# A two-layer graph network with an eigendecomposition: one masking operation for two in the Householder steps below 128, and the weights' sums in another order

### What is the reference?

```python
def reference(x, adj, W1, W2, W3, V1, b1, V2, b2):   # x (64, 256, 256), adj (256, 256), all float32
    # layer 0: three graph convolutions with the weighting adj * adj
    h = maximum(layernorm(x), 0.0)
    conv = lambda x, W: einsum('nm,bmh->bnh', adj * adj, einsum('bnf,fh->bnh', x, W))
    x = x + conv(relu(conv(relu(conv(h, W1)), W2)), W3)
    # layer 1: through the eigenvectors of the normalised Laplacian
    h = maximum(layernorm(x), 0.0)
    L_norm = D^-1/2 (D - adj) D^-1/2, D = diag(deg)
    _, U = eigh(L_norm)                                # 256 x 256
    agg = einsum('mn,bnd->bmd', U.T, h)
    out = relu(agg @ V1 + b1) @ V2 + b2
    return x + einsum('nm,bmd->bnd', U, out)
```

### What was edited?

In the steps below 127 the next column under the diagonal (`x_next`) is formed by one `tensor_tensor` over both blocks, with a copy of the mask `below` that lies in PSUM (`under`, written once in the setup), where there were two `tensor_scalar` with the mask in SBUF. The `memset` of the row's head is gone; ScalarE's square begins one column further right instead. GpSimd makes the eight sums of the second layer's weights two a step in steps 0 to 3, in the order of the products that use them (they were made four a step in steps 0 and 1), and the sums of the third in steps 4 and 5 (they were made in steps 2 and 3). TensorE waits for each of these sums at the first product that reads it, in every pair, where it waited once a pair for all eight.

```diff
@@ -177,6 +177,7 @@
         p_turn = (ps[0], ps[2])
         ring = ps[4:8]
         p2 = [ps[0:4], ps[4:8]]
+        under = ps[3][:, :].rearrange("p (a n) -> p a n", a=NB)
         edge, edge_signed = ps[3][:, 0:N], ps[3][:, N:2 * N]
         top_mass, crossing = (ps[1][:, NB * 16 * i:NB * 16 * i + NB * 16].rearrange("p (a m) -> p a m", a=NB) for i in range(2))
         top, sides, keep_sign, flips = (ps[1][:, N + NB * i:N + NB * i + NB] for i in range(4))
@@ -221,7 +222,7 @@
 
         def columns(k0):
 
-            return max(k0, P) if k0 + 1 >= P else k0
+            return max(k0, P) if k0 + 1 >= P else k0 + 1
 
 
 
@@ -320,7 +321,7 @@
                     "P5": (backT[:, :, :], h2[:, 3, :, :])}[p][half]
 
 
-        S_TURNS = [(n, half) for half in range(2) for n in (1, 2, 3, 4)]
+        S_TURNS = [(n, half) for n in (1, 2, 4, 3) for half in range(2)]
         ADDS = [(name, half) for name in ("C12", "C22", "C11") for half in range(2)]
         LAST_OF = {"C12": "P3", "C22": "P7", "C11": "P2"}
         ONTO = {"P6": "P1", "P3": "P5", "P7": "P6", "P4": "P7"}
@@ -409,8 +410,8 @@
             late = [[e[1:] for e in es if e[0] > s * tau + 2.2] for s, es in enumerate(by_slot)]
             return early, late, pool_turns
 
-        for first, last, steps, _ in GROUPS:
-            assert last - first == 1 or steps % 2 == 0
+        for (first, last, steps, _), k0 in zip(GROUPS, FIRST_STEP):
+            assert last - first == 1 or steps % 2 == 0 and k0 + 1 >= P
 
         @block.sync
         def _(sp):
@@ -533,7 +534,7 @@
                 a, b, op = {1: (lower[0], lower[1], ALU.add), 2: (weight_sum(half, 1), upper[0], ALU.subtract),
                             3: (upper[0], lower[0], ALU.subtract), 4: (upper[1], weight_sum(half, 2), ALU.subtract)}[n]
                 if n > 1:
-                    pool.wait_ge(sums_ready, 4 * half + n - 1)
+                    pool.wait_ge(sums_ready, S_TURNS.index(({2: 1, 3: 1, 4: 2}[n], half)) + 1)
                 pool.tensor_tensor(weight_sum(half, n), a, b, op).then_inc(sums_ready, 1)
 
             def sum_of_w3(n, half):
@@ -611,11 +612,11 @@
                     if isinstance(t, int) and t == 0:
                         if s == 0:
                             pool.wait_ge(load_w, 16 * 6)
-                        for n, half in S_TURNS[4 * s:4 * s + 4]:
+                        for n, half in S_TURNS[2 * s:2 * s + 2]:
                             sum_of_weights(n, half)
-                        if 2 <= s < 4:
+                        if 4 <= s < 6:
                             for n in range(1, 5):
-                                sum_of_w3(n, s - 2)
+                                sum_of_w3(n, s - 4)
                     for kind, n in pool_turns[s]:
                         in_turn(t, kind, n)
                 for j in range(2):
@@ -1009,10 +1010,7 @@
                 done(17)
                 at(second_update(1))
                 dve.wait_ge(col_ready, k + 2)
-                for b in range(NB):
-                    ins = dve.tensor_scalar(x_next[:, b:b + 1], col[:, b:b + 1], below[:, b, here:here + 1], None, ALU.mult)
-                at(ins)
-                at(dve.memset(head, 0.0), HOUSE - 20)
+                at(dve.tensor_tensor(x_next, col[:, :], under[:, :, here], ALU.mult), HOUSE - 19)
 
             def householder_one(k, p_here, p_last):
 
@@ -1078,6 +1076,7 @@
             link(dve.memset(xr[:, :], 0.0))
             for p_here in p_turn:
                 link(dve.memset(at_row(p_here, 4), 0.0))
+            link(dve.tensor_copy(under, below[:, :, :]))
             link(dve.tensor_tensor(at_row(p_turn[1], 3), A[:, :, 0], below[:, :, 0], ALU.mult))
             dve.wait_ge(house_v, 1)
             dve.tensor_copy(col[:, :], A[:, :, 0]).then_inc(col_ready, 1)
@@ -1527,8 +1526,8 @@
                     pe.wait_ge(turn_s, 4 * pair + {"P5": 1, "P6": 2, "P7": 3, "P4": 4}[stage])
                 if (stage, j) == ("P1", 0):
                     pe.wait_ge(load_w, 16 * 6)
-                if (stage, j) == ("P5", 0):
-                    pe.wait_ge(sums_ready, len(S_TURNS))
+                if stage in ("P5", "P6", "P7", "P3"):
+                    pe.wait_ge(sums_ready, S_TURNS.index(({"P5": 1, "P6": 2, "P7": 3, "P3": 4}[stage], j)) + 1)
                 if (stage, j) == ("G1", 0):
                     pe.wait_ge(fin, len(FINS) * pair + len(FINS))
                 if (stage, j) == ("G2", 0):
```

### What did one profiled run look like?

How to read it: one execution, slowest core, us unless ns; L and a number is a source line. 1 busy time by engine, 2 the same in 40 slices (tenths; PEclk the granted TensorE clock), 3 DMA queues, 4 the chain that set the end, 5 groups by cost and what they waited for, 6 DMA issues and landing times.

```text
span 2261.1 us, 47549 instructions
## 1 busy us (share of the span) xinstructions
PE 2238.3 (99%) x12586; PEld 1905.3 (84%) x12586; DVE 1932.7 (85%) x10818; ACT 1151.1 (51%) x2901; POOL 1159.6 (51%) x1889
## 2 busy tenths in 40 slices
PE   8999999999999999999999999999999999999999
PEld 5777888888888888888888888888888888889998
DVE  7999999999888888888777778989999997547776
ACT  5555555555555555555555544444444444344554
POOL 6455555545555555555555557544555554343332
PEclk9999999999999999999999999999999999999999
DMA  3000000000000000000000000000000001024443
GB/s 105 29 29 29 16 24 29 29 29 20 29 29 29 29 29 19 19 28 28 28 28 28 28 29 20 29 29 19 24 25 28 28 28 38 19 80 132 135 132 107
DMA packets 90031, 90.14 MB, mean 40 GB/s; under 512 B 5376, under 2 KB 89088, under 8 KB 89856
## 3 DMA queue, kind: packets, MB, share of 16 engines
q1 hardware_dynamic: 89856, 88.23, 12.2%
HBM read 54.66 MB, written 33.55 MB: 39 GB/s over the span
## 4 chain that ended last, share of the span: by engine, by line
PE 91%; DVE 7%; ACT 1%; issue 1%; POOL 0%; DVEq 0%; ACTq 0%; POOLq 0%
PE ps L1550 74%; PE ps L1740 10%; PE ps L1472 3%; PE ps L1750 1%; DVE A L961 1%; PE ps L1683 1%; DVE A L965 1%; ACT squares L709 1%; DVE prods L998 1%; DVE xrow_sb L970 1%; ACT root_s L711 0%; DVE ps L1013 0%; DVE sc L979 0%; DVE sc L982 0%; DVE qcol L984 0%
## 5 line engine op out<-in xcount | busy, mean ns | idle before, releaser
L501 POOL COPY Eb<-sc 128x1 f32<-128x1 f32 (+1 forms) x254 | 46.7, 184 | 451.6 <-DVE v L986 231.9
L1550 PE MATMUL ps<-agg2T,w 128*128 128x256 f32 x1024 | 239.2, 379 | 0.0
L1550 PE MATMUL ps<-hid2T,xin 128*128 128x256 f32 x1024 | 236.1, 379 | 0.7 <-ACT h2T L754 0.7
L1550 PE MATMUL ps<-weightT,hid 128*128 128x256 f32 x1024 | 236.7, 379 | 0.0
L1550 PE MATMUL ps<-w,aggT 128*128 128x512 f32 x512 | 231.7, 592 | 0.0
L1550 PEld LDWEIGHTS ps<-weightT,hid 128*128 128x128 f32 x1024 | 189.5, 191 | 36.7 <-issue 14.3
L1550 PEld LDWEIGHTS ps<-hid2T,xin 128*128 128x128 f32 x1024 | 189.0, 190 | 26.2 <-ACT h2T L754 1.1
L1550 PEld LDWEIGHTS ps<-agg2T,w 128*128 128x128 f32 x1024 | 188.5, 190 | 25.3
L754 ACT ACTIVATE hid2T<-ps 128x512 f32<-128x512 f32 x256 | 151.0, 590 | 94.9 <-PE ps L1550 92.9
L1166 DVE SCALAR_TENSOR_TENSOR ahead<-ps,ne,ahead 128x14 f32<-128x14 f32 (+1 forms) x1020 | 189.9, 228 | 0.0
L1163 DVE RECIPROCAL ps<-ahead 128x14 f32<-128x14 f32 (+1 forms) x1024 | 188.3, 230 | 0.1
(11 more groups left out here) (387 smaller groups left out, 6194.3 us busy)
## 6 DMA issues: line engine op xcount, KB each, us to landing
xl<-in_x_dram SPq DMA_DIRECT2D x64, 256.0 KB, 2.8
xr<-in_x_dram SPq DMA_DIRECT2D x64, 256.0 KB, 2.8
x_dram<-xr SPq DMA_DIRECT2D x64, 256.0 KB, 2.3
xin<-x_dram SPq DMA_DIRECT2D x64, 256.0 KB, 2.8
out_dram<-xin SPq DMA_DIRECT2D x64, 256.0 KB, 2.2
w<-in_L_gnn_W_dram SPq DMA_DIRECT2D x1, 2048.0 KB, 10.3
w<-in_L_gnn_W_dram SPq DMA_DIRECT2D x1, 1024.0 KB, 12.2
w<-in_L_gnn_W_dram SPq DMA_DIRECT2D x1, 512.0 KB, 5.2
```

Source lines behind the costliest of these rows:

```text
L501: pool.tensor_copy(Eb[:, bass.ds(k, 1)], sc[:, 4:5])
L1550: ins = pe.matmul(dst, a, b, start=start, stop=stop, skip_group_check=plan_.units[i][0][0] in "PG")
```

### How fast was the old version?

| what | value |
| --- | --- |
| median of three runs | 2262.76 us (2262.43 to 2263.21) |
| profiled execution: time, span | 2262.78 us, 2261.1 us |
| TensorE matmul busy | 2238.3 us (99%) |
| VectorE busy | 1932.7 us (85%) |
| ScalarE, GpSimd busy | 1151.1 us (51%), 1159.6 us (51%) |
| chain that ended last | TensorE 91%, VectorE 7%, ScalarE 1%, issue 1% |
| from 20 to 80 us: TensorE, VectorE busy | 59.61, 57.00 of 60 us |
| from 200 to 400 us: TensorE, VectorE busy | 199.62, 188.56 of 200 us |

### What did the forecast say?

VectorE's closed loop was taken to hold back the steps before about 60, TensorE to bound the rest. Savings of 6.1 and 2.7 us sum to 8.8 us, giving 2254.0 us, between 2250.5 and 2258.2.

### Faster or slower?

Run time stayed within half a per cent, down by 0.26%.

| kernel | median | range | runs |
| --- | --- | --- | --- |
| before | 2262.59 us | 2261.94 to 2263.21 | 9 |
| with the change | 2256.76 us | 2255.76 to 2257.72 | 9 |

The ratio is 0.9974, with a 95% interval from 0.9964 to 0.9984: 5.8 us faster, where 8.8 us were forecast. The profiled execution took 2256.79 us, its span is 2255.1 us. One execution of the kernel before, beside the last two experiments, took 5996.6 us at a granted clock of 0.40 and is left out of their ratios; every other clock on record is 0.999 or 1.00.

A forecast was written before the change was run, and what follows sets the result against it.

The forecast's parts named there:

- TensorE is 99% busy, yet VectorE sets the early steps: Early steps: VectorE's late `col` holds TensorE back by 0.32 us at step 14 and 0.07 us at step 49.
- The stretch from the masking to the next copy goes from 0.43 to about 0.24 us, 0.19 us a step: VectorE's end of step: one operation of 0.17 us plus a hand-over of some 0.05 us leave about 0.24 us.
- The gain holds to step 32 in full and fades until step 60: 8.8 us: Steps before 60: 32 steps save 0.19 us each, 6.1 us; the next 28 save half of it, 2.7 us.
- the prediction's own line of what VectorE held back: Straight line through steps 14 and 49: VectorE holds back 0.42 us at step 0, nothing from about step 60.
- The copy of the mask into PSUM is hidden: Ahead of step 0: costs VectorE about 0.7 us once, while TensorE is still busy with other products.
- TensorE's added waits hide under matmuls: TensorE, every pair: the added semaphore waits should hide under matmuls under way, so no cost was counted.
- the way to a slower kernel: TensorE: seven added waits a pair not hidden, 0.06 us each in 32 pairs, 13 us, ending at 2267 us; slower 0.04.
- The weights' sums move GpSimd's work within the first pair; TensorE did not wait for them before: GpSimd, first pair: the sums only move within the pair, TensorE had not waited for them; no cost was counted.

The follow-up runs named there:

- the last two experiments: Kernel before without the `memset`, square one column further right: 2259.19 us; masking's part alone with the mask read from SBUF, no PSUM copy: 2263.04 us.

### Why was the prediction right, and the term that it left out?

The main cause of the 5.8 us: below step 60 the Householder steps were held back by VectorE's closed loop and not by TensorE, and the change shortens that loop by 0.24 us a step. With the masking's part of the change alone (one operation for two with the mask in PSUM, no `memset`) the kernel took 2254.32 us against 2262.18 us. The other part takes some 2 us back: with the masking's part and only the last weights' sums moved, from steps 2 and 3 to steps 4 and 5, it took 2256.37 us, nearly the 2256.76 us of the whole change.

- "TensorE is 99% busy, yet VectorE sets the early steps." Right. TensorE turned `col` into a row every 5.94 us near step 14 and every 5.62 us where VectorE no longer mattered. The list of TensorE's waits showed only 0.6 us for `col` in the first 720 us, since a matmul's modelled end covers the gap; the starts showed 0.3 us a step.
- "The stretch from the masking to the next copy goes from 0.43 to about 0.24 us, 0.19 us a step." Right in kind, a fifth too small in size. The stretch went to 0.19 us, 0.24 us less: the hand-over taken as 0.05 us measured 0.04 us, and the operation 0.15 us and not 0.17 us. Taking only the `memset` away gave 0.06 us of it (2259.19 us); the rest is the single operation's.
- "The gain holds to step 32 in full and fades until step 60: 8.8 us." The end was right, and the sum by luck. Both kernels have TensorE's 5.62 us from step 60 on. But the changed kernel had it from step 27 already, and around the end of each pair's group of 11 steps some gained 0.02 to 0.13 us even early. By the prediction's own line of what VectorE held back (0.42 us at step 0, nothing at step 60) a saving of 0.24 us a step would give some 10.3 us (an estimate). With the masking's part alone the row of step 121 came 8.4 us earlier, counted from step 0: 6.3 us by step 32, where 6.1 us were forecast, and 2.1 us behind it, where 2.7 us were. A saving priced too small and a gain taken as too even made up for each other. The median fell by 7.9 us.
- "The copy of the mask into PSUM is hidden." Right. It took VectorE 0.69 us, and still `col` was ready at 16.74 us, 1.9 us before TensorE's first row at 18.61 us; before the change that row started at 18.59 us.
- "TensorE's added waits hide under matmuls." Right. With the sums' part of the change alone (the weights' sums in their new order and steps, TensorE's eight waits a pair) the distance to the kernel before was 1.55 us at step 12 and 1.57 us at step 120; the nearly ten pairs between, with seven more waits each, had cost 0.02 us. The price of 0.06 us a wait, on which the way to a slower kernel rested, stood in no row, and its 13 us did not come.
- "The weights' sums move GpSimd's work within the first pair; TensorE did not wait for them before." This is the step that failed, and it is the missing term. The question asked was whether TensorE would wait for these sums. It did not. What waited was the work behind them in GpSimd's order: additions of products, for which ScalarE stands still, in order, ahead of the square of step 6. That took ScalarE 3.34 us, VectorE 2.34 us and TensorE 1.97 us, and made one period 8.01 us instead of 5.77 us. The sums' part alone, put into the kernel before, made it 1.9 us slower (2264.11 us), and the trace has 1.8 us of it in that period. Putting those sums behind the additions of their step, in the changed kernel, left a loss of 1.4 us against the masking's part alone (2255.68 us), since GpSimd had no gap in the next steps either.
- The sum with this term is 8.4 - 2.2 = 6.2 us; the traces show 6.2 us at the end of the steps, the medians 5.8 us. The stated range was wide enough for the missing 2.2 us, which were not among its reasons.

One thing the prediction took too lightly without being hurt by it. It priced the new operation by one of the setup that reads both operands from SBUF, as if the mask's place did not matter. It decides: the same single operation with the mask in SBUF, the `memset` gone as well, took 2263.04 us, no faster than before. In 35 of 127 steps it did not end before the GpSimd operation beside it had, and lasted up to 1.24 us. The two operations that stood there before read the same mask in SBUF too, but as their scalar operand, one element a partition; all 254 took 209 to 217 ns, though 119 of them began while GpSimd had a `tensor_tensor` under way.

### What carries over to other kernels?

Where two engines form a loop, compare the starts of the same instruction a period apart with the pace of an undisturbed stretch: a TensorE that was 99% busy in the records was still 5% behind its own pace (5.94 us a step against 5.62 us). Before moving work of an engine that seems to have time, write down what stands behind it in that engine's order, who waits for that, and what stands behind the waiter; here it was ScalarE, working in order, that carried GpSimd's delay into the loop. And where VectorE reads two tensors from SBUF beside a busy GpSimd, try one of them in PSUM.

### What did the runs show of the hardware?

A VectorE `tensor_tensor` of two elements a partition, with both inputs in SBUF, that starts while a GpSimd `tensor_tensor` of 512 elements a partition runs is not slowed by a share: when more than 0.2 us of GpSimd's was left, it ended 0.02 to 0.04 us after GpSimd's, however much was left (it took 0.72 to 1.24 us in 15 steps and 0.23 to 0.52 us in 20; beside none it takes 0.16 us). With one of the inputs in PSUM it took 150 to 158 ns in all 127 steps. The Trainium skill's page "SBUF — State Buffer", section "SBUF: two separate sides", describes it as a port pair that VectorE and GpSimd share under an exclusive lock, held by whichever starts first for its whole instruction; a VectorE operation with two SBUF inputs takes part, against a GpSimd operation that reads SBUF. The 35 held operations with the mask in SBUF agree with that rule, and so does the kernel with the mask in PSUM. They agree on who is first, too: with the mask in SBUF, a masking operation that started before GpSimd's (55.67 us against 55.81 us, 0.16 us long) was not held. One masking operation differs from the rule: it started 0.13 us into a GpSimd `tensor_tensor` of two elements a partition, a power, that is recorded with 0.70 us, and was not held. Why is open.

```profile
738.29 0.70 POOL L520 TENSOR_TENSOR stat<-stat,mhalf 128x2 f32<-128x2 f32 x1
...
738.42 0.16 DVE L1012 TENSOR_TENSOR ps<-col,below 128x2 f32<-128x2 f32 x1
```

A turned row costs TensorE less where its column was there early: its two matmuls take 0.22 us of TensorE's pace near 100 us in the changed kernel for `qcol` (99.59 to 99.81 us), and 0.27 us for `col`, whose weight load had waited for VectorE (96.30 to 96.57 us).
